# Perceiver block, quantised feed-forward: scales on GpSimd, x's scaling and rounding on ScalarE, turns three groups deep

## The edit

In the feed-forward, per group: the clip of the largest magnitude, its reciprocal and the scaling by 127 (three VectorE instructions, twice a group) become a clip with a multiply by 1/127 and a power of -1 on GpSimd, twice a group; the factor for the weights (one VectorE instruction, twice a group) becomes a GpSimd multiply; x's scaling and its last rounding step go from VectorE to ScalarE. The order of the steps in each stream is new, the streams reach from group g-3 to g+3, and the turns placed in compression's last three turns are now -3, -2 and -1. A small VectorE multiply by 1/127 per kernel (w_fac) goes.

```diff
-                    ffn_pe(pe, g - G)          # likewise ffn_act, ffn_dve, ffn_pool
+                    ffn_pe(pe, g - G - 1)
...
         def ffn_pe(pe, turn=None):
             def body(g, par, near):
-                # turn_hidden(g - 2), gate_up(g), down(g - 2), turn_x(g + 1)
+                if near(1):
+                    turn_x(g + 1)
+                if near(-3):
+                    down(g - 3)
+                if near(1):
+                    gate_up(g + 1)
+                if near(-2):
+                    turn_hidden(g - 2)
-            pipeline(pe, body, 2, 2, turn, 3)
+            pipeline(pe, body, 1, 3, turn, 1)
...
         def ffn_act(act, turn=None):
+            def scale_x(g):
+                act.wait_ge(s["f_s"], g + 1)
+                act.wait_ge(s["f_b"], g)
+                nc.scalar.activation(f_x[:], xn[:], ACT.Identity, bias=round_c[:, 0:1], scale=f_s[:, 0:1]).then_inc(s["f_a"], 1)
+            def whole_x(g):
+                act.wait_ge(s["f_b"], g + 1)
+                act.wait_ge(s["f_t_mm"], g)
+                nc.scalar.activation(f_xq[:], f_y[:], ACT.Identity, bias=minus_round[:, 0:1], scale=1.0).then_inc(s["f_c"], 1)
             def body(g, par, near):
-                # hidden_copy(g - 2), silu(g), scale_hidden(g - 1), whole_hidden(g - 1), x_copy(g + 1)
+                # scale_x(g + 1), silu(g), whole_x(g + 1), hidden_copy(g - 3), x_copy(g + 1),
+                # scale_hidden(g - 1), whole_hidden(g - 2)
...
         def ffn_dve(dve, turn=None):
-            def scales(g, src, mx, r, sc, fac, wf, names, src_done, sc_read, fac_read):
-                a_mx, a_clip, a_r, a_s, a_fac = names
-                dve.wait_ge(*src_done)
-                dve.tensor_reduce(mx[:], src, AX.X, ALU.max, apply_absolute_value=True).then_inc(s[a_mx], 1)
-                dve.wait_ge(s[a_mx], g + 1)
-                dve.tensor_scalar(mx[:], mx[:], 1e-5, None, ALU.max).then_inc(s[a_clip], 1)
-                dve.wait_ge(s[a_clip], g + 1)
-                dve.reciprocal(r[:], mx[:]).then_inc(s[a_r], 1)
-                dve.wait_ge(*fac_read)
-                dve.tensor_scalar(fac, wf, mx[:, 0:1], None, ALU.mult).then_inc(s[a_fac], 1)
-                dve.wait_ge(s[a_r], g + 1)
-                dve.wait_ge(*sc_read)
-                dve.tensor_scalar(sc[:], r[:], 127.0, None, ALU.mult).then_inc(s[a_s], 1)
             def body(g, par, near):
-                # scales(g - 1) of hidden, ln_stats(g + 2), product(g), scales(g + 1) of x, f_x(g + 1),
-                # clip_hidden(g - 1), clip_x(g + 1), f_xq(g + 1), update(g - 2), ln_apply(g + 2)
+                # clip_hidden(g - 2), clip_x(g + 1), normalise(g + 2), product(g), x_max(g + 2),
+                # ln_stats(g + 3), hidden_max(g), update(g - 3)
...
         def ffn_pool(pool, turn=None):
+            def x_scale(g):
+                wait_apart(pool, (s["f_mx"], g + 1), (s["f_fac"], g))
+                pool.tensor_scalar(f_cl[:], f_mx[:], 1e-5, 1.0 / 127.0, ALU.max, ALU.mult).then_inc(s["f_clip"], 1)
+                pool.wait_ge(s["f_clip"], g + 1)
+                pool.wait_ge(s["f_a"], g)
+                pool.tensor_tensor(f_s[:], f_cl[:], minus_one[:], ALU.pow).then_inc(s["f_s"], 1)
+            def x_factor(g):
+                pool.wait_ge(s["f_clip"], g + 1)
+                pool.wait_ge(s["f_up"], g)
+                pool.tensor_tensor(f_fac[:], w_m[:, 0:2], f_cl[:].broadcast_to([P, 2]), ALU.mult).then_inc(s["f_fac"], 1)
+            def hidden_factor(g, par):
+                pool.wait_ge(s["f_clip2"], g + 1)
+                at_least(pool, "x_upd", 5 * G + g - 1)
+                pool.tensor_tensor(g_fac[:, par], w_m[:, 2:3], g_cl[:], ALU.mult).then_inc(s["f_fac2"], 1)
             def body(g, par, near):
-                # ln_pow(g + 2)
+                # x_factor(g + 1), x_scale(g + 2), ln_pow(g + 3), hidden_factor(g - 1), hidden_scale(g)
```

More of the change, by code:

```diff
@@ L119, in perceiver @@
             f_a f_b f_c f_t_mm f_t f_gu_mm f_gate f_up f_mx2 f_clip2 f_s2 f_fac2 f_a2 f_b2 f_c2 f_t2_mm f_t2
-            f_dn_mm x_moved fw_r identb_sb m_clip se_clip c_gbs xkeep f_r f_r2
+            f_dn_mm x_moved fw_r identb_sb m_clip se_clip c_gbs xkeep minus_one
             m_xw""".split()
@@ L781, in perceiver @@
         w_abs, w_m, w_r = sb("w_abs", [P, 3]), sb("w_m", [P, 3]), sb("w_r", [P, 3])
-        w_fac = sb("w_fac", [P, 3])
         ones = sb("ones", [P, P])
@@ L875, in logits_T @@
                 if isinstance(g, int) and g == 0:
-                    pe.wait_ge(s["f_wmean"], 2)
+                    pe.wait_ge(s["fw_r"], 1)
                 pe.wait_ge(s["m_xrT"], g + 1)
@@ L1274, in weight_scales @@
             dve.reciprocal(w_r[:], w_m[:]).then_inc(s["fw_r"], 1)
-            dve.tensor_scalar(w_fac[:], w_m[:], 1.0 / 127.0, None, ALU.mult).then_inc(s["f_wmean"], 1)
         def moe_pe(pe):
@@ L1430, in ternary @@
                 dve.wait_ge(s["fw_r"], 1)
-                dve.wait_ge(s["f_wmean"], 2)
+                dve.wait_ge(s["fw_r"], 1)
                 for i, w in enumerate(ffn_weights):
@@ L1512, in body @@
                 if isinstance(g, int) and g >= G - 2:
-                    ffn_act(act, g - G)
+                    ffn_act(act, g - G - 1)
             pipeline(act, body, 3, 1, turn, 3)
@@ L1556, in body @@
                 if isinstance(g, int) and g >= G - 2:
-                    ffn_dve(dve, g - G)
+                    ffn_dve(dve, g - G - 1)
             pipeline(dve, body, 3, 1, turn, 3)
@@ L1568, in body @@
                 if isinstance(g, int) and g >= G - 2:
-                    ffn_pool(pool, g - G)
+                    ffn_pool(pool, g - G - 1)
             pipeline(pool, body, 3, 1, turn, 3)
-        f_mx, f_r, f_s = sb("f_mx_sb", [P, 1]), sb("f_r", [P, 1]), sb("f_s_sb", [P, 1])
+        f_mx, f_cl, f_s = sb("f_mx_sb", [P, 1]), sb("f_cl", [P, 1]), sb("f_s_sb", [P, 1])
         f_fac = sb("f_fac_sb", [P, 2])
@@ L1581, in perceiver @@
         round_c, minus_round = sb("round_c", [P, 1]), sb("minus_round", [P, 1])
-        g_mx, g_r, g_s, g_fac = sb("g_mx", [P, 1]), sb("g_r", [P, 1]), sb("g_s", [P, 1]), sb("g_fac", [P, 2, 1])
+        g_mx, g_cl, g_s, g_fac = sb("g_mx", [P, 1]), sb("g_cl", [P, 1]), sb("g_s", [P, 1]), sb("g_fac", [P, 2, 1])
+        minus_one = sb("minus_one", [P, 1])
         g_q, g_qT = sb("g_q", [P, HID], BF16), sb("g_qT", [P, KH * P], BF16)
@@ L1591, in ffn_pe, with turn_x, gate_up @@
         def ffn_pe(pe, turn=None):
+            def turn_x(g):
+                pe.wait_ge(s["f_c"], g + 1)
+                pe.wait_ge(s["f_t"], g)
+                pe.transpose(f_tp, f_xq[:], identb[:]).then_inc(s["f_t_mm"], 1)
+            def gate_up(g):
+                pe.wait_ge(s["f_t"], g + 1)
+                pe.wait_ge(s["f_up"], g)
+                for i in range(2):
+                    mm = pe.matmul(GUB[i][:, :], f_xqT[:], wq[i][:], start=True, stop=True)
+                mm.then_inc(s["f_gu_mm"], 1)
@@ new lines, in turn_hidden, with down @@
+            def turn_hidden(g):
+                pe.wait_ge(s["f_c2"], g + 1)
+                pe.wait_ge(s["f_t2"], g)
+                for j in range(KH):
+                    mm = pe.transpose(g_tp[:, j * P:(j + 1) * P], g_q[:, j * P:(j + 1) * P], identb[:])
+                mm.then_inc(s["f_t2_mm"], 1)
+            def down(g):
+                pe.wait_ge(s["f_t2"], g + 1)
+                pe.wait_ge(s["x_upd"], 5 * G + g)
+                for j in range(KH):
+                    mm = pe.matmul(KVB[:, 0:D], g_qT[:, j * P:(j + 1) * P], wq[2][:, j * D:(j + 1) * D],
+                                   start=(j == 0), stop=(j == KH - 1))
+                mm.then_inc(s["f_dn_mm"], 1)
@@ new lines, in body, with ffn_act, x_copy, silu @@
+            def body(g, par, near):
+                if near(1):
[6 more added lines that the diff above has]
+                    turn_hidden(g - 2)
+            if turn == -1:
+                pe.wait_ge(s["f_wq3"], 3)
+                pe.wait_ge(s["identb_sb"], 3)
+            pipeline(pe, body, 1, 3, turn, 1)
+        def ffn_act(act, turn=None):
+            def scale_x(g):
[6 more added lines that the diff above has]
+                nc.scalar.activation(f_xq[:], f_y[:], ACT.Identity, bias=minus_round[:, 0:1], scale=1.0).then_inc(s["f_c"], 1)
+            def x_copy(g):
+                act.wait_ge(s["f_t_mm"], g + 1)
+                act.wait_ge(s["f_gu_mm"], g)
+                nc.scalar.copy(f_xqT[:], f_tp).then_inc(s["f_t"], 1)
+            def silu(g):
+                act.wait_ge(s["f_gu_mm"], g + 1)
+                act.wait_ge(s["f_fac"], g + 1)
+                act.wait_ge(s["f_up"], g)
+                nc.scalar.activation(gate[:], GUB[0][:, :], ACT.Silu, bias=0.0, scale=f_fac[:, 0:1]).then_inc(s["f_gate"], 1)
+            def scale_hidden(g, par):
+                act.wait_ge(s["f_s2"], g + 1)
+                act.wait_ge(s["f_b2"], g)
+                nc.scalar.activation(g_x[:], gu[:, par], ACT.Identity, bias=round_c[:, 0:1],
```

(140 more changed lines are left out.)

## The program it belongs to

```python
def _weight_quant(w):
    scale = 1.0 / jnp.clip(jnp.mean(jnp.abs(w)), 1e-05)
    return jnp.clip(jnp.round(w * scale), -1.0, 1.0) / scale
def _act_quant(x):
    scale = 127.0 / jnp.clip(jnp.max(jnp.abs(x), axis=-1, keepdims=True), 1e-05)
    return jnp.clip(jnp.round(x * scale), -128.0, 127.0) / scale
def _bitlinear(x, w):
    return jnp.einsum('bsi,oi->bso', _act_quant(x), _weight_quant(w))
# compression
x = x + _L1_attn_ref(_layernorm(x, axis=-1), ...)
# feed-forward, inner width 512
n = _layernorm(x, axis=-1)
gate = jax.nn.silu(_bitlinear(n, w_gate))
up = _bitlinear(n, w_up)
x = x + _bitlinear(gate * up, w_down)
```

## Where the time went without the edit

| | before |
|---|---|
| median of 3 runs | 992.65 us (992.43 to 993.52) |
| profiled execution, its own time | 992.82 us |
| its span | 991.0 us |
| TensorE busy | 868.1 us (88%) |
| VectorE busy | 665.6 us (67%) |
| ScalarE busy | 696.1 us (70%) |
| GpSimd busy | 381.2 us (38%) |
| transposes of quantised x, one for each group (L1615) | 16, idle before them 49.8 us |

### One profiled run, no edit

One profiled execution on the slowest core, in us unless ns is written; L12 is line 12 of the kernel. 1 busy time (PEld: TensorE's weight loads), 2 busy tenths in 40 slices (PEclk: granted clock), 3 DMA queues, 4 the chain that ended last, 5 costly groups with the idle time before them and its releaser, 6 DMA issues. The chain is left out here.

```text
span 991.0 us, 27388 instructions
## 1 busy us (share of the span) xinstructions
PE 868.1 (88%) x8142; PEld 577.8 (58%) x8142; DVE 665.6 (67%) x1827; ACT 696.1 (70%) x2009; POOL 381.2 (38%) x740
## 2 busy tenths in 40 slices
PE   6999999999678888789999998999999999793343
PEld 4777777776566777623333334777777777451121
DVE  3787787788468898742122223777877887687886
ACT  4888888887235666677777776888888888333554
POOL 3554564463647767400000002444644654431110
PEclk9999999999689999999999999999999999655555
DMA  6111111111000000000000000111111110000000
GB/s 223 39 37 32 38 36 37 37 33 33 1 1 2 1 1 2 1 1 2 1 1 2 1 1 18 39 32 42 32 37 37 32 37 17 2 1 0 0 21 22
DMA packets 23529, 23.06 MB, mean 23 GB/s; under 512 B 2224, under 2 KB 22832, under 8 KB 23344
## 3 DMA queue, kind: packets, MB, share of 16 engines
q1 hardware_dynamic: 23472, 22.32, 7.4%
HBM read 21.26 MB, written 1.05 MB: 23 GB/s over the span
## 5 line engine op out<-in xcount | busy, mean ns | idle before, releaser
L450 ACT ACTIVATE probs<-scores_ps,neg_max 128x257 f32<-128x257 f32 x512 | 236.4, 475 | 28.5 <-DVE neg_max L529 28.3
L529 DVE TENSOR_REDUCE neg_max<-scores_ps 128x1 f32<-128x257 f32 x512 | 184.4, 417 | 43.4 <-PE scores_ps L286 43.3
L294 PE MATMUL bank<-cols_first,probs 128*128 128x128 f32 x1024 | 148.1, 277 | 0.4 <-DVE x_all L563 0.4
L294 PEld LDWEIGHTS bank<-cols_first,probs 128*128 128x128 f32 x1024 | 116.0, 141 | 18.4 <-issue 16.4
L224 POOL TENSOR_SCALAR veps<-mv 128x1 f32<-128x1 f32 x80 | 17.9, 224 | 256.8 <-DVE mv L218 256.7
L1364 ACT ACTIVATE probs<-scores_ps 128x512 f32<-128x512 f32 x172 | 91.2, 602 | 30.6 <-PE scores_ps L1293 15.5
L286 PE MATMUL scores_ps<-kT,q_bd 32*128 32x257 f32 x1024 | 109.6, 428 | 2.7 <-ACT probs L450 0.8
L450 ACT ACTIVATION_READ_ACCUMULATOR probs<-scores_ps,neg_max 128x1 f32 x512 | 103.9, 203 | 0.0
L676 POOL TENSOR_TENSOR oH<-oT 128x256 f32<-128x256 f32 x32 | 23.3, 729 | 191.5 <-DVE oT L556 191.5
L548 DVE COPY v_key<-bank 128x256 f32<-128x256 f32 x128 | 54.3, 424 | 44.6 <-PE bank L273 27.4
L649 POOL TENSOR_TENSOR ctxT<-ctxT,cols_first 128x256 f32<-128x256 f32 x128 | 77.2, 614 | 9.7 <-DMA ctxT<-in_ctx_main 9.7
(11 more groups left out here) (211 smaller groups left out, 1955.1 us busy)
## 6 DMA issues: line engine op xcount, KB each, us to landing
ctxT<-in_ctx_main SPq DMA_DIRECT2D x128, 128.0 KB, 2.0
cols_last<-in_cols_last SPq DMA_DIRECT2D x1, 1057.5 KB, 10.5
x_all<-in_x SPq DMA_DIRECT2D x1, 960.0 KB, 7.3
cols_moe<-in_cols_moe SPq DMA_DIRECT2D x1, 769.0 KB, 7.3
cols_self<-in_cols_self SPq DMA_DIRECT2D x1, 644.0 KB, 8.3
out_x<-x_all SPq DMA_DIRECT2D x1, 512.0 KB, 3.2
row_rest<-in_row_rest SPq DMA_DIRECT2D x1, 449.0 KB, 8.4
out_x<-x_all SPq DMA_DIRECT2D x1, 384.0 KB, 3.3
```

The lines of the kernel that those rows point to most:

```text
L294: mm = pe.transpose(PTB[k][:, (c % 2 * KB + kb) * P:(c % 2 * KB + kb + 1) * P], probs[:, b, c, kb * P:(kb + 1) * P], ident[:])
L450: nc.scalar.activation(probs[:, b, c, :], bank[c][:, 0:KM + 1], ACT.Exp, bias=neg_max[:, b, c:c + 1], scale=1.0, accum_out=row_sum[:, b, c ...
L529: dve.tensor_reduce(neg_max[:, b, c:c + 1], bank[c][:, 0:KM + 1], AX.X, ALU.max, negate=True).then_inc(s["mx_sb"], 1)
```

## Expected

The prediction took VectorE to bound the feed-forward's 5.34 us turns; 1.58 us less over fifteen intervals saves 23.7 us, the last group pays about 0.3 us, the fill nothing: 992.65 - 23.4 = 969.3 us, range 963 to 976.

## Timing with the edit

Run time went down by 2.6%.

With the change the kernel takes 967.37 us, the median of 4 runs (965.90 to 969.99), against 993.09 us for the kernel before in the same comparison. The ratio is 0.9744, with a 95% interval of 0.9724 to 0.9765: faster by 2.6%. The profiled execution took 966.59 us, and its span is 964.7 us; before they were 992.82 and 991.0 us.

The account below looks back on a forecast made before the run.

Parts of the forecast that it names:

- VectorE bounds the steady turns.: Feed-forward's steady turns: VectorE sets the 5.34 us turn, busy 4.7 us of it, with only 0.3 us waiting for silu.
- What leaves VectorE lies on that path, 1.58 us a turn.: Feed-forward turn: moved scale instructions (0.58 and 0.60 us) and x's scaling and rounding (0.4 us) shorten it to 3.76 us.
- the new loop: Across three engines, from x's scaling through silu, product, largest magnitude, GpSimd's clip and power to the next scaling: about 3 us.
- 23.7 us: Saving forecast over the fifteen intervals between sixteen groups, at 1.58 us each.
- GpSimd "near 2.9 us": GpSimd's load a turn: 0.7 us plus 2.15 us for two more powers, two clips and two factors.
- ScalarE "gets about 0.55 us": ScalarE's added load a turn: two passes over 128x128, bringing it to 3.55 us busy, less where neighbours overlap.
- a turn of 3.76: Forecast length in us of the new feed-forward turn, after 1.58 us leaves VectorE; little below it was expected.
- The last group pays about 0.3 us.: End of the feed-forward: the slower power on the last group's open chain costs about 0.3 us.
- The fill comes out about even.: Start of the feed-forward: the fill, one turn deeper but hidden in compression, costs about nothing.
- The rival: GpSimd's in-order stream, its factor waiting for VectorE's update, closes a 5.5 us loop: 995 us; chance of slower 0.02.

## Review

### Why the prediction was right, and where its reasons were short

The main cause of the gain is that two limits were lifted together. In the kernel before, a turn of 5.33 us was held by VectorE's stream, full but for a wait of 0.3 us for silu and its own small gaps, and at the same time by a loop. The loop went from silu of a group to its product, then on the same engine to the scale of the next group's x, and from there to the gate matmul and the next silu. This last stretch had two branches of nearly the same length: x's own rounding and transpose, and the clipping, rounding and transposes of hidden rows, which stood in front of the gate matmul in the streams.

The change takes about 1.6 us a turn off VectorE (busy 4.6 us of a turn of 5.33 before, 3.0 of 3.45 after) and prepares x a group further ahead, with the gate matmul in front of the hidden rows' transposes, so that the product no longer stands between x's largest magnitude and the next silu. Either alone gives nothing: the new order with all work on VectorE took 993.16 us (ratio 0.9999), the moved work in the old order 1006.35 us (ratio 1.0126), both together 967.37 us (0.9744). The first of these has a reserve: its turn of 5.75 us holds only 4.9 us of VectorE's work, and another placing of its small instructions was not run. How much of the new order's part is the order and how much the greater depth was not separated.

Point by point:

- **"VectorE bounds the steady turns."** True but half. It was read from a busy share of 88% and a short wait for silu. That wait, present in every turn, was the trace of a closed loop: from one product to the next 5.2 us, by the chain of waits in the trace. With the moved work in the old order VectorE was busy only half the time and a turn still took 6.14 us.
- **"What leaves VectorE lies on that path, 1.58 us a turn."** This is the step that failed in its reason. The subtraction is only valid because the new order breaks the loop, which I didn't say: I summed the new loop to about 3 us but never the old one. Summed over the trace, the old one comes to the whole turn, and of the 1.58 us only x's small instructions and its scaling, about 0.8 us, stand in its longer branch. The size of the work was about right: VectorE's busy time fell by 1.6 us a turn. The turn fell by more, 1.88 us in the steady state and 1.81 us over all fifteen intervals, 27.2 us where I had 23.7 us, since VectorE's idle time went down too, from 0.7 to 0.4 us a turn, for which I had no term.
- **GpSimd "near 2.9 us".** Its eight instructions do take 2.9 us in a turn, but with the gaps between them its stream fills the turn of 3.45 us. I left out those gaps (0.19 us before each clip, less elsewhere) and foresaw no stretching of the power, from 0.57 to 0.71 or 0.79 us in every second turn. GpSimd's stream is the limit of the new turn: with one more power of 0.56 us a turn grew by 0.47 us. VectorE and ScalarE are close behind it, with waits of 0.3 and 0.14 us a turn.
- **ScalarE "gets about 0.55 us".** The two passes take 0.49 and 0.39 us, 0.88 us together. I took 0.27 us each from the copy of the same shape; the passes here read per-row operands, the scaling two of them (scale and bias), the rounding one. The Trainium skill, "ScalarE: Activation LUTs", section "What ACT_TABLE_LOAD costs", gives 186 ns plus 0.833 ns an element and about 93 ns for each such operand; an estimate by it is 479 and 386 ns, and the trace agrees with 488 and 389 ns. I had 3.55 us of ScalarE's time in a turn of 3.76; it was busy 3.3 us in a turn of 3.45, as its neighbours overlap, and so had no more room than I had given it. With these two passes back on VectorE the turn was 3.68 us instead of 3.45.
- **"The last group pays about 0.3 us."** The drain, from the last product to the last update, got 1.4 us longer (7.09 to 8.51 us). A stream that is one group deeper has one turn more to empty, and the power on GpSimd is longer than the reciprocal and scaling; how the 1.4 us divide wasn't measured. One wait can be read: the last group's largest magnitude was ready at 955.08 us, but GpSimd clipped it from 955.86, behind the factor of the group before, which had waited for VectorE's update until 955.34.
- **"The fill comes out about even."** 0.5 us longer, counted from the same update in compression.
- **The rival: GpSimd's small instructions and waits at twice their price close a loop of 5.5 us a turn, 995 us.** It didn't come to that: its stream took 3.45 us a turn. But GpSimd does limit the new turn.

The misses partly cancel: 3.5 us more from the turns, 1.1 us less from the drain, 0.5 us less from the fill. So 969.3 us stood close to 967.37 us, in part by luck; and that the old loop went at all was no result of the sum, which had no term for it.

### What to carry to other kernels

Before a busy engine's work is subtracted from a turn, close the loop: follow one group's result through every engine until it releases the next group's same step, through steps of other groups too where they stand in front in an in-order stream, and sum it. Where an in-order stream waits a little in every turn, such a loop can be about as long as the stream; here moving work off the engine alone lost 1.3%, until the order took a step out of the loop. And when the work arrives on another engine, count that engine's stream with its gaps; at the end of this change three engines stood within some tenths of a microsecond of each other, and a further move, of two multiplies a turn from GpSimd to VectorE, made the turn 0.27 us longer.

### What was unexpected of the hardware

GpSimd's power of 128x1 for the layer norm takes 0.57 us in most places, but more when it starts just after VectorE's clipping pass over 128x512, and no more when it starts 0.1 us before it. The kernel after, first before the pass and then behind its start:

```profile
925.23 0.57 POOL L226 TENSOR_TENSOR rstd<-veps,pow_half 128x1 f32<-128x1 f32 x1
...
925.33 0.43 DVE L1716 TENSOR_SCALAR rows_kept<-rows_kept 128x512 f32<-128x512 f32 x1 [0.17 <-ACT g_q L1664]
```

```profile
921.60 0.43 DVE L1716 TENSOR_SCALAR rows_kept<-rows_kept 128x512 f32<-128x512 f32 x1
...
921.67 0.79 POOL L226 TENSOR_TENSOR rstd<-veps,pow_half 128x1 f32<-128x1 f32 x1
```

A multiply went from 0.19 to 0.42 us in the same position (949.43 us, VectorE's pass from 949.38). So tiny GpSimd instructions pay for a neighbour's large one, 0.14 to 0.27 us in the seven powers of the feed-forward that started within such a pass, on the engine that limits the turn. The start isn't all: a power that started 0.36 us before a pass took 0.81 us (906.48 us), and a clip 0.03 us before one took 0.50 instead of 0.23 us (952.90 us). With x's two passes back on VectorE the mean of the layer norm's power between 920 and 950 us was 0.79 us, against 0.66 in the kernel after. The Trainium skill, "SBUF — State Buffer", section "Who interferes with whom", says that VectorE in a two-port mode, which a tensor_scalar can enter, and GpSimd take a shared port pair as an exclusive lock, and that the second to issue fully blocks. The trace agrees that GpSimd loses time when it issues second; but the stretch is about 0.15 us shorter than a wait for the end of VectorE's pass would be (0.36 us in the second fence above, against 0.22 us more than usual). In the other order it doesn't agree: the pass that started 0.1 us after the power took 0.43 us, as ever.

The small multiplies cost GpSimd no more than VectorE: 195 and 202 ns for the two factors after, 209 and 194 ns on VectorE before. The Trainium skill, "GPSIMD Engine Reference", section "4.1 Engine selection", advises VectorE for elementwise work on a tile, GpSimd being about twice as slow with two inputs; at one or two elements a row this case doesn't show that factor.
